# Loads in three groups, and tile 0's expert centring and recurrent keys moved beside its group products

## The chip, the cores and the metric

The kernel runs on one core of a Trainium2 chip. The metric is device time in microseconds (us) of one launch, from outside the program; the median of several runs counts. A core has five engines that run their own instruction streams and meet only at semaphores: TensorE (PE, matmuls into PSUM banks), VectorE (DVE, elementwise and reductions), ScalarE (ACT, activations and copies), GpSimd (POOL) and SyncE (SP, which here issues all transfers). Sixteen DMA engines move the data that SP's queue hands to them.

## What is computed

Eight rows of 2048 byte ids pass through one layer of a small language model, all in float32, with a width of 64. `_layernorm` is a plain normalization.

```python
# 1. tokens: 32 Fourier bins of each row, one phase per position, a two-layer net
signal = byte_ids / 127.5 - 1.0
X = fft(signal)[:, :32]
feats = [abs(X) * freq, sin(angle(X) + shift(pos)), cos(angle(X) + shift(pos))]   # cut to 64 features
h = gelu(layer_norm(feats @ w1 + b1) * gamma + beta) @ w2 + b2
# 2. attention: o = layer_norm(_layernorm(h)); qkv = o @ slow_W.T, 8 heads of 32
q, k, rk = sum_norm(elu(q) + 1), sum_norm(elu(k) + 1), softmax(rk)
W += (beta * (v - W k)) k^T ; z = W q                     # a delta rule, per position
R += (rbeta * (rv - R rk)) rk^T ; hs = z + R softmax(hs)  # a recurrence over rows
h = h + _layernorm(h) + hs @ out_W.T
# 3. 16 experts, the best two of each token mixed, a normalization
x = _layernorm(h)
top, idx = top_k(x @ gate_w + gate_b, 2)
moe = sum(softmax(top) * (relu(x @ w1e + b1e) @ w2e + b2e)[idx])
h = h + _layernorm(x + moe) * gamma + beta
```

The scan runs over the eight rows of the batch, so that all 2048 positions are independent of each other in it.

## The kernel before

The 2048 positions are cut into sixteen tiles of 128, one position per partition; each tile holds all eight rows. The work has a setup, an encoder, and an iteration per tile.

**Setup.** SP issues 31 loads in a row (`load`, L383, called from L386 on), each adding to the one semaphore `loaded`: ids, the Fourier table `dft` (128 rows of 12,288 bytes), four pieces of the first layer's weights `w1ext`, `freq`, then the phase table `phase` (97 rows of 9,216 bytes), the identity, encoder vectors and weights, slow_W twice, out_W, and the attention's and the experts' weights. DVE, PE and ACT each begin with a wait for all 31. Then PE computes the Fourier bins (L1022), which DVE turns into eight scaled copies of the first layer, `wb` (L569 to L593). PE meanwhile transposes slow_W (L1029), ACT copies and sorts it (L1339, L1349). Then PE makes the mean over the input rows of all expert weights, in four groups of two products (L1034, L1035), and of the gate (L1036, L1037), and DVE subtracts them (L599, L602), as a part of its stage `setup`. PE's first product of the encoder, `hidden(0)` (L1048), waits for the end of that stage.

**Encoder.** Eight pairs of tiles: PE products (L1048), ACT squares (L1362), DVE sums and a Newton square root (L610 to L619), PE transposes (L1055), ACT's gelu (L1372), PE's second layer (L1066). DVE then writes the tokens into `h_all` (L626). All tiles pass through it before the first iteration begins.

**Before iteration 0.** DVE runs `front(0)`, `front(1)` (normalizations, L519 to L656) and `elu(0)` (L666, L669). PE and ACT form the keys and queries of tile 0 (`keys`, L1128; L1422, L1424), then the work of the list `BESIDE` for tile 0: values `v` for eight rows, recurrent values `rv` in pairs (L1096), and the group products `gram` in four units (L1159). The PSUM banks `ring_ps` are handed round in an order written out by hand (`ring_order`, `RING`, `fill`): the position of an item in it tells PE and ACT which of two banks it has, and which count to wait for.

**Group products.** The 128 positions are cut into groups of eight; a unit multiplies keys against keys and queries for a quarter of them. ACT copies a unit's four banks into the bounce buffer `gram` (which lies in `exT`; L1436, L1438), SP moves it with eight transfers into the DRAM scratch `gram_rows` (L430), and ACT's copies of the next unit wait until these have landed (`gram_moved`). After the fourth unit SP waits for all of them and loads the scratch back as `raw`, one row per position, with eight transfers (L436).

**Iteration 0** on DVE, in this order: `mix` (reciprocals, L679 to L693; it waits for `raw`), `dot` (L702, L705), `delta` (14 small steps, L776, L781), `rk_prep` (L723, L726), two steps of `elu(1)`, `rk_sum` (after ACT's exponential, L1454; L734 to L743), `init` (L713, L715), `r_dot` (15 steps, L755 to L762), `r_delta` (13 small steps), and then the recurrence `rec` in two halves of the heads, woven together, from L819 on. PE, in the same iteration: four `rk` pairs (L1096), `o_turned(1)` (L1104), the keys of tile 1, then the sums of the recurrence (L1223), with the items of `BESIDE` for tile 1 between them. From iteration 1 on the experts of the tile before run beside the recurrence (POOL L487, PE L1266, L1280, ACT L1479); iterations 2 to 13 are a loop on every engine.

Of the kernel before, what the change touches and what calls it, by code (L numbers as in the profile page):

```python
# [17 lines left out]
P = 128  # L18
ROWS, T = 8, 2048
NT = T // P  # L20
# [75 lines left out]
RING = {-1: ring_order(False, False, True), 0: ring_order(False, True, True), NT - 1: ring_order(True, True, False),  # L96
# [4 lines left out]
STEPS = dict(setup=20 + RSQRT + ROWS + 8, encode=9 + RSQRT, front=NORM + 6 + RSQRT, mix=6, dots=2, elu=5, rkprep=2, rksum=4, rdots=15,  # L101
# [7 lines left out]
def fill(t, what, i=0):  # L109

    start = len(RING[-1]) + len(RING[0])
# [72 lines left out]
def build(nc, x, freq, tw1, tb1, tgam, tbet, tw2, tb2, slow, outw, lng, lnb, gw, gate_bias, fw1, fb1, fw2, fb2,  # L184
          fgam, fbet, dft_d, phase_d, ident_d, rank_d, out):
    ctx = ExitStack()
    with ctx:
# [15 lines left out]
        token_ps = [vec_ps, y_ps]  # L203

# [70 lines left out]
        gram_rows = nc.dram_tensor("gram_rows", (GRAMS, ROWS, HALF_GRAMS, H * SLOTS), F32, kind="Internal").ap()  # L275
        hb = sb("hb", [P, ROWS, D])
# [40 lines left out]
        loaded = sem("loaded")  # L317
# [38 lines left out]
        gram_moved = sem("gram_moved")  # L356
        raw_loaded = sem("raw_loaded")
# [3 lines left out]
        N_LOADS = 31  # L361
# [17 lines left out]
        def _(sp):  # L379
            n = [0]  # L380

            def load(dst, src):
                sp.dma_start(dst, src).then_inc(loaded, 16)  # L383
                n[0] += 1

            load(ids, x.rearrange("b (p c) -> p b c", c=TC))  # L386
            load(dft, dft_d)
            load(w1ext[0:BINS], tw1[BINS:2 * BINS, :])
            load(w1ext[BINS:2 * BINS], tw1[BINS:2 * BINS, :])
            load(w1ext[2 * BINS:3 * BINS], tw1[0:BINS, :])  # L390
            load(w1ext[3 * BINS:FEATS], row(tb1))
            load(fb, col(freq))
            load(phase, phase_d)
            load(ident[:], ident_d)
            load(gam_enc, col(tgam))
            load(bet_enc, col(tbet))
            load(w2e, tw2)
            load(b2e, row(tb2).broadcast_to([P, D]))
            load(slow_raw[:, :, 0, :], slow.rearrange("(c p) d -> p c d", p=SLOW_CHUNK))
            load(slow_raw[:, :, 1, :], slow.rearrange("(c p) d -> p c d", p=SLOW_CHUNK))  # L400
            load(outw_raw, outw)
            for half in (0, D):
                load(lngb[half:half + D, 0:1], col(lng))
                load(lngb[half:half + D, 1:2], col(lnb))
# [610 lines left out]
        def _(pe):  # L1015
# [279 lines left out]
            def iteration(t):  # L1295
# [3 lines left out]
                for i in range(ROWS // 2):  # L1299
                    pair(t, "rk", i, RKC)  # L1300
# [291 lines left out]
```

## Time and profile before

| | us |
|---|---|
| median of 3 runs | 2781.18 (2780.07 to 2790.58) |
| the profiled execution | 2799.92 |
| its span, first to last instruction | 2798.0 |
| DVE busy | 2305.6 (82%) |
| PE busy | 1962.4 (70%) |
| ACT busy | 900.4 (32%) |
| POOL busy | 377.7 (13%) |
| mean granted clock of TensorE | 0.817 of 2.4 GHz |

The profile is one execution. An engine's busy time is a sum over stages that have different limits, so it doesn't say what an edit in one stage is worth. That is read from the chain of waits (the work that ended last, followed back from the end, so that each piece was released by the one before it), from the timeline of an engine in the stage, and from the idle time in front of an instruction, which stands in square brackets with what ended it.

### The profile page before, as it was taken

What the parts mean: (1) busy time and instruction counts of PE and PEld (TensorE: products, weight loads), DVE (VectorE), ACT (ScalarE), POOL (GpSimd) and SP (SyncE); (2) the same over time, 40 slices, a digit from 0 to 9 for tenths busy, and PEclk for the clock granted to TensorE, in tenths of its full rate; (3) what the DMA queues carried; (4) which work ended last, traced back from release to release, by engine and by line L of the source; (5) the groups of instructions that cost most, each with busy time, mean ns of one, the idle gap of its engine ahead of it and who ended that gap; (6) DMA issues with size and microseconds to landing.
All of it is one profiled execution on the core that took longest, in us unless ns stands there. A gap on an engine that the chain in (4) does not pass through costs nothing.

```text
span 2798.0 us, 42675 instructions
## 1 busy us (share of the span) xinstructions
PE 1962.4 (70%) x13746; PEld 1204.3 (43%) x13746; DVE 2305.6 (82%) x5152; ACT 900.4 (32%) x1920; POOL 377.7 (13%) x261
## 2 busy tenths in 40 slices
PE   1784376858685867768685858778686858686665
PEld 1452262626354443526263534536263534535251
DVE  0473889899898989888898989798888979798971
ACT  0343223333342323233333424232333324242212
POOL 0000002020120303020201102030202102030302
PEclk9895597979696988879697979688696969788787
DMA  3000002021111202020211111020201101020202
GB/s 74 0 0 8 8 16 61 16 54 28 32 39 28 51 16 64 19 61 21 54 28 32 40 35 44 15 64 19 61 21 47 35 25 44 14 65 17 65 1 69
DMA packets 101067, 97.36 MB, mean 35 GB/s; under 512 B 38878, under 2 KB 67839, under 8 KB 100609
## 3 DMA queue, kind: packets, MB, share of 16 engines
q1 hardware_dynamic: 100834, 94.33, 13.1%
q8 instruction: 137, 2.24, 0.3%
q14 instruction: 96, 0.79, 0.1%
HBM read 80.64 MB, written 13.63 MB: 34 GB/s over the span
## 4 chain that ended last, share of the span: by engine, by line
DVE 53%; PE 23%; issue 13%; ACT 6%; SPq 3%; DMA 1%; DVEq 0%; POOL 0%; ACTq 0%; POOLq 0%
PE h_ps L1223 6%; DVE prod L839 6%; DVE hs L755 6%; DVE zprod L819 5%; DVE rdots L759 5%; DVE qd L843 4%; DVE prod L858 4%; PE ring_ps L1096 3%; DVE hs L795 2%; SPq L383 2%; PE ring_ps L1128 2%; PE vec_ps L1195 2%; PE l_pair L1266 2%; PE y_ps L1280 1%; PE ring_ps L1183 1%
## 5 line engine op out<-in xcount | busy, mean ns | idle before, releaser
L487 POOL TENSOR_TENSOR gx<-xT,gb 128x512 f32<-128x512 f32 x256 | 377.0, 1475 | 2400.6 <-DMA gb<-g_rows 1798.2
L1223 PE MATMUL h_ps<-prod,ident 128*128 128x128 f32 x2304 | 323.5, 300 | 160.5 <-DVE prod L858 160.5
L1266 PE MATMUL l_pair<-gx,w 64*128 64x512 f32 x1024 | 325.9, 713 | 104.5 <-POOL gx L487 60.0
L1223 PEld LDWEIGHTS h_ps<-prod,ident 128*128 128x128 f32 x2304 | 300.5, 211 | 184.5 <-DVE prod L858 181.8
L1479 ACT ACTIVATE hT<-l_pair 128x1024 f32<-128x1024 f32 x256 | 263.3, 1028 | 301.7 <-PE l_pair L1266 301.6
L1223 PE MATMUL h_ps<-zprod,ident 128*128 128x128 f32 x2304 | 304.3, 288 | 29.6 <-DVE zprod L819 26.4
L1223 PEld LDWEIGHTS h_ps<-zprod,ident 128*128 128x128 f32 x2304 | 278.9, 199 | 85.2 <-issue 45.5
L1280 PE MATMUL y_ps<-hT,w 128*64 128x512 f32 x1024 | 290.8, 648 | 0.1
L839 DVE TENSOR_TENSOR prod<-rk,eh 128x384 f32<-128x384 f32 (+6 forms) x224 | 237.6, 1102 | 15.0 <-ACT eh L1521 13.4
L1096 PE MATMUL ring_ps<-slowT,oT 64*128 64x256 f32 (+1 forms) x768 | 203.6, 496 | 65.3 <-ACT v L1401 38.0
L1266 PEld LDWEIGHTS l_pair<-gx,w 64*128 64x128 f32 x1024 | 89.2, 204 | 267.8 <-issue 225.4
L843 DVE TENSOR_REDUCE qd<-prod 128x12 f32<-128x384 f32 (+6 forms) x224 | 201.9, 942 | 0.0
L819 DVE TENSOR_TENSOR zprod<-dots,u 128x128 f32<-128x128 f32 (+7 forms) x256 | 198.6, 815 | 2.9 <-PE h_ps L1223 1.3
L1521 ACT ACTIVATE eh<-eh 128x128 f32<-128x128 f32 x224 | 69.6, 311 | 400.8 <-DVE eh L870 399.2
L1128 PE MATMUL ring_ps<-oT,slowT 64*128 64x512 f32 x256 | 125.2, 1071 | 100.2 <-ACT kqT L1424 78.3
L1096 PEld LDWEIGHTS ring_ps<-slowT,oT 64*128 64x128 f32 x768 | 109.8, 223 | 183.1 <-issue 79.8
L858 DVE TENSOR_TENSOR prod<-ru,qd 128x128 f32<-128x128 f32 (+7 forms) x256 | 183.2, 757 | 0.0
L755 DVE TENSOR_TENSOR hs<-rk 128x1792 f32<-128x1792 f32 (+6 forms) x112 | 166.8, 1489 | 4.9
L1436 ACT COPY exT<-l_pair 128x512 f32<-128x512 f32 x128 | 68.7, 589 | 233.4 <-DMA gram_rows<-exT 151.3
L759 DVE TENSOR_REDUCE rdots<-hs 128x56 f32<-128x1792 f32 (+6 forms) x112 | 136.6, 1220 | 3.8
L1280 PEld LDWEIGHTS y_ps<-hT,w 128*64 128x64 f32 x1024 | 52.2, 139 | 201.6 <-issue 198.8
L945 DVE TENSOR_TENSOR cen<-y_ps,xf 128x512 f32<-128x512 f32 x16 | 11.1, 692 | 133.0 <-PE y_ps L1292 133.0
(194 smaller groups left out, 2946.6 us busy)
## 6 DMA issues: line engine op xcount, KB each, us to landing
gb<-g_rows SPq DMA_DIRECT2D x256, 256.0 KB, 3.9
gram_rows<-exT SPq DMA_DIRECT2D x512, 16.0 KB, 1.8
raw<-gram_rows SPq DMA_DIRECT2D x128, 64.0 KB, 2.3
out_h<-h_all SPq DMA_DIRECT2D x16, 256.0 KB, 2.8
kqT<-in_dft SPq DMA_DIRECT2D x1, 1536.0 KB
w<-in_L_ffn_w SPq DMA_DIRECT2D x3, 512.0 KB
g_rows<-gT SPq DMA_DIRECT2D x16, 64.0 KB, 1.5
prod<-in_phase SPq DMA_DIRECT2D x1, 873.0 KB
```

The costliest lines, as they stand in the source:

```text
L487: pool.tensor_tensor(gx[e % 2][:], xT[:], gb[slot][:, e % CHUNK, :], ALU.mult).then_inc(gx_ready, 1)
L755: a.did(V.tensor_tensor(rprod[:, :, 0:m, :], rk[:, :, i + 2:, :], rk[:, :, i + 1:i + 2, :].broadcast_to([P, H, m, DH]), ALU.mult))
L759: a.did(V.tensor_reduce(rdots[:, :, i, i + 1:], rprod[:, :, 0:m, :], AX, ALU.add))
L819: a.did(V.tensor_tensor(zprod[:, hh, 0:m, :], dots[:, hh, 0:m, ROWS + i].unsqueeze(3).broadcast_to([P, HH, m, DH]), u[:, hh, 0:m, :], ALU. ...
L839: a.did(V.tensor_tensor(p_[:, :, 0:m + 1, :], rk[:, hh, 0:m + 1, :], eh_.unsqueeze(2).broadcast_to([P, HH, m + 1, DH]), ALU.mult))
L843: a.did(V.tensor_reduce(qd_[:, :, 0:m + 1], p_[:, :, 0:m + 1, :], AX, ALU.add))
L858: a.did(V.tensor_tensor(p_[:, :, 0:m, :], ru[:, hh, 0:m, :], qd_[:, :, 1:m + 1].unsqueeze(3).broadcast_to([P, HH, m, DH]), ALU.mult))
L1096: return T_.matmul(ps[:, at:at + n], oT[half:half + D, r // 2, :], slowT[half:half + D, c0:c0 + n], start=True, stop=True)
L1223: mm = T_.matmul(h_ps[half][:, 0:HH * DH], ident[:], src[:, half * HH:(half + 1) * HH, j, :], start=(j == 0 and not last), stop=(j == m - ...
L1266: mm = T_.matmul(l1_ps[a], w1[rows, e, :], gx[e % 2][rows, :], start=True, stop=True)
L1280: mm = T_.matmul(y_ps[a * D:(a + 1) * D, :], w2[:, e, :], hT[e % 2][:, a, :], start=(e == 0), stop=(e == E - 1), skip_group_check=True)
L1479: S.activation(hT[e % 2][:], l1_pair[:], ACT.Relu).then_inc(hT_ready, 1)
```

## The change

The change has five parts.

- **Loads.** One semaphore per group: `loaded[0]` for seven loads (ids, dft, w1ext, freq), `loaded[1]` for fourteen (identity, slow_W, out_W, the phase table as 96 partitions and one, the encoder's rest, lngb), `loaded[2]` for eleven (rank, gate, experts, last normalization). DVE and PE begin after group 0; PE's transposes, ACT's start and the end of DVE's setup wait for group 1.
- **Centring of the experts.** It leaves the setup. PE makes the products (`ffn_centre`) in iteration 0, one group after each unit of group products, into h_ps[0], h_ps[1], vec_ps and h_ps[0] again; the fourth group waits for the first step of DVE's new stage `ffnset`, which subtracts them and is run after `r_dot(0)`.
- **Group products of tile 0.** They are taken out of the items before iteration 0 and put behind its `rk` pairs. Two bounce buffers are used in turn there (`gram` in exT, `gram2` in u), with a second semaphore, `first_moved`.
- **Order of DVE.** In iteration 0 `rk_prep`, `rk_sum`, `r_dot` and `ffn_set` run after the first step of `mix` and before its wait for `raw`. In all iterations `mix` takes the reciprocal of `be` before that wait. `elu(0)` is woven into `front(1)`.
- **Order of ACT.** In iteration 0 the copies of the group products and, after the first of them, the exponential of the recurrent keys come before `o_taken(1)`.

```diff
+GRAM0 = [("gram0", i) for i in range(8)]
-RING = {-1: ring_order(False, False, True), 0: ring_order(False, True, True), NT - 1: ring_order(True, True, False),
+RING = {-1: [one for one in ring_order(False, False, True) if one[0] != "gram"],
+        0: OWN + GRAM0 + ring_order(False, False, True), NT - 1: ring_order(True, True, False),
         NT: ring_order(True, False, False)}
...
+    if isinstance(t, int) and t == -1 and what == "gram":
+        t, what = 0, "gram0"
...
+        centre_ps = [h_ps[0][:], h_ps[1][:], vec_ps[:], h_ps[0][:]]
...
+        gram2 = u[:].rearrange("p h s d -> p (h s d)").rearrange("p (n j m) -> p n j m", n=GROUP, j=PER_UNIT)
+
+        def moved(t, n):
+            return min(n, MOVES // 2) if is_first(t) else t * MOVES - MOVES // 2 + n
+
+        def bounce(t, unit):
+            return gram2 if is_first(t) and unit % 2 else gram
...
-            load(fb, col(freq))
-            load(phase, phase_d)
-            load(ident[:], ident_d)
...
+            load(fb, col(freq), 0)
+            load(ident[:], ident_d, 1)
+            load(slow_raw[:, :, 0, :], slow.rearrange("(c p) d -> p c d", p=SLOW_CHUNK), 1)
+            load(slow_raw[:, :, 1, :], slow.rearrange("(c p) d -> p c d", p=SLOW_CHUNK), 1)
+            load(outw_raw, outw, 1)
+            load(phase[0:FEATS - 1], phase_d[0:FEATS - 1], 1)
+            load(phase[FEATS - 1:FEATS], phase_d[FEATS - 1:FEATS], 1)
...
                         sp.dma_start(gram_rows[2 * n:2 * n + 2, :, PER_UNIT * u:PER_UNIT * (u + 1), :].rearrange(
-                            "a s j m -> (a s) (j m)"), gram[n::GROUP, n].rearrange("p j m -> p (j m)")
-                            ).then_inc(gram_moved, 16)
-                sp.wait_ge(gram_moved, t * MOVES + MOVES)
+                            "a s j m -> (a s) (j m)"), bounce(t, u)[n::GROUP, n].rearrange("p j m -> p (j m)")
+                            ).then_inc(first_moved if is_first(t) and u % 2 else gram_moved, 16)
+                sp.wait_ge(gram_moved, moved(t, MOVES))
+                if is_first(t):
+                    sp.wait_ge(first_moved, MOVES // 2)
...
-            dve.wait_ge(loaded, 16 * N_LOADS)
+            dve.wait_ge(loaded[0], 16 * LOADED[0])
...
-            dve.wait_ge(ffn_centred, 5)
-            for c in range(4):
-                part = w1[:, 4 * c:4 * c + 4, :].rearrange("p e f -> p (e f)")
-                a.did(V.tensor_tensor(part, part, centred[c], ALU.subtract))
...
+            dve.wait_ge(loaded[1], 16 * LOADED[1])
+            a.did(V.tensor_reduce(head_sum[:], ident[:].rearrange("p (c d) -> p c d", d=DH), AX, ALU.add))
             a.close()
...
+            def ffn_set():
+
+                a = stage("ffnset", 0)
+                dve.wait_ge(loaded[2], 16 * LOADED[2])
+                for c in range(4):
+                    part = w1[:, 4 * c:4 * c + 4, :].rearrange("p e f -> p (e f)")
+                    dve.wait_ge(ffn_centred, 1 + c)
+                    a.did(V.tensor_tensor(part, part, centre_ps[c], ALU.subtract))
+                dve.wait_ge(ffn_centred, 5)
...
                 a.did(V.tensor_scalar(be[:], be[:], 1.0, None, ALU.add))
+                a.settle()
+                a.did(V.reciprocal(br[:], be[:]))
+                yield
                 dve.wait_ge(raw_loaded, t * LOADS + LOADS)
                 a.did(V.reciprocal(ik[:], raw[:, 0, :, 0:ROWS]))
-                a.settle()
-                a.did(V.reciprocal(br[:], be[:]))
...
                 if first:
-                    run(chain(mix(t), dot(t), changes))
+                    mixing = mix(t)
+                    run(islice(mixing, 1))
                     run(rk_prep(t))
+                    run(rk_sum(t))
+                    run(r_dot(t))
+                    ffn_set()
+                    run(chain(mixing, dot(t), changes))
                     run(islice(keys, 2))
-                    run(rk_sum(t))
...
-                run(chain(init(t), r_dot(t), r_delta(t)))
+                run(chain(init(t), () if first else r_dot(t), r_delta(t)))
...
-            run(front(1))
-            run(elu(0))
+            second = front(1)
+            weave(elu(0), second, 6)
+            run(second)
...
-            pe.wait_ge(loaded, 16 * N_LOADS)
-
-            pe.wait_ge(setup_steps, 7)
+            pe.wait_ge(loaded[0], 16 * LOADED[0])
+            pe.wait_ge(setup_steps, 6)
...
+            pe.wait_ge(loaded[1], 16 * LOADED[1])
             for c in range(SLOW_CHUNKS):
...
+            def ffn_centre(c):
+
+                if c == 0:
+                    pe.wait_ge(loaded[2], 16 * LOADED[2])
+                    pe.wait_ge(token_stored, NT)
+                if c == 3:
+                    pe.wait_ge(v_did["ffnset"], 1)
+                some = (b1_row, b1_row2)[c // 2][:, 512 * (c % 2):512 * (c % 2) + 512]
+                T_.matmul(centre_ps[c], mean_of, w1[0:D, 4 * c:4 * c + 4, :].rearrange("p e f -> p (e f)"), start=True, stop=False)
+                T_.matmul(centre_ps[c], minus_of, some, start=False, stop=True).then_inc(ffn_centred, 1)
+                if c == 3:
+                    T_.matmul(y_ps[:, 0:E], mean_of, gate_w[0:D], start=True, stop=False)
+                    T_.matmul(y_ps[:, 0:E], minus_of, gate_b, start=False, stop=True).then_inc(ffn_centred, 1)
...
                     pair(t, "rk", i, RKC)
+                if first:
+                    for u in range(UNITS):
+                        ahead(0, "gram", u)
+                        ffn_centre(u)
                 if not last:
                     o_turned(t + 1)
...
-            act.wait_ge(loaded, 16 * N_LOADS)
+            act.wait_ge(loaded[1], 16 * LOADED[1])
...
-                wait(act, gram_moved, t * MOVES + 16 * GROUP * u)
+                if is_first(t):
+                    wait(act, first_moved if u % 2 else gram_moved, 16 * GROUP * (u // 2))
+                else:
+                    act.wait_ge(gram_moved, moved(t, 16 * GROUP * u))
...
                 rk_taken(t)
+                if first:
+                    for u in range(UNITS):
+                        ahead_taken(0, "gram", u)
+                        if u == 0:
+                            rk_exps(0)
```

The two lists before iteration 0, PE's and ACT's, leave out the items named `gram` in the same way.

## Rows read from the trace of the kernel before

**Rows 1.** Chain of waits, 0 to 330 us: start us, us, what

```profile
56.37 3.19 DMA gamb<-in_L_ffn_beta
...
60.28 10.38 PE vec_ps L1022 x64
...
90.36 2.00 PE h_ps L1035 x2
...
93.53 2.48 DVE w L599 x4
...
96.35 3.78 PE l_pair L1048 x4
```

**Rows 2.** Stretches: length, busy PE to POOL, granted clock, DMA share, GB/s

```profile
0.00:8.00 8.00, 0.00 (x0) 0.00 (x0) 1.07 (x5) 0.00 (x0) 0.73 (x5) 1.00 0.65 213
...
35.00:36.00 1.00, 0.00 (x0) 0.00 (x0) 0.00 (x0) 0.00 (x0) 0.00 (x0) 1.00 0.07 28
...
44.00:45.00 1.00, 0.00 (x0) 0.00 (x0) 0.00 (x0) 0.00 (x0) 0.00 (x0) 1.00 0.94 212
```

**Rows 3.** Timeline of the setup, DVE and ACT: start us, us, what

```profile
75.17 2.54 DVE L593 TENSOR_SCALAR kqT<-rv 97x128 f32<-97x128 f32 x8
...
76.67 1.84 ACT L1349 COPY slowT<-ru 128x256 f32<-128x256 f32 x7
...
94.03 0.41 ACT L1357 COPY hs<-prod 97x256 f32<-97x256 f32 x1
```

**Rows 4.** Line L1048, PE: durations in ns, least, median, most

```profile
L1048 PE MATMUL l_pair<-kqT,hs x32: 592/1061/1222, 96.3 to 189.1; 97*128 97x512 f32 x32
```

**Rows 5.** Two more stretches: encoder's start, tile 0's keys

```profile
104.00:133.00 29.00, 21.36 (x62) 14.06 (x63) 14.93 (x41) 8.16 (x12) 0.00 (x0) 0.59 0.00 0
...
217.00:244.00 27.00, 16.93 (x36) 7.46 (x36) 15.15 (x41) 13.29 (x28) 0.00 (x0) 0.50 0.00 0
```

**Rows 6.** The chain of waits again, tile 0's group products

```profile
244.15 0.48 PE l_pair L1159 x2
...
246.22 1.05 ACT exT L1436 x2
...
272.02 1.07 ACT exT L1436 x2
...
278.45 1.79 DMA gram_rows<-exT
```

**Rows 7.** Timelines of PE and ACT behind the group products

```profile
275.78 8.24 PE L1096 MATMUL ring_ps<-slowT,oT 64*128 64x256 f32 x24
...
284.12 1.09 PE L1104 MATMUL ring_ps<-ident,onorm 128*128 128x128 f32 x4
...
294.10 0.62 ACT L1424 ACTIVATE kqT<-ring_ps 128x512 f32<-128x512 f32 x1
```

**Rows 8.** DVE's timeline from the raw rows to tile 0's recurrence

```profile
287.33 0.55 DVE L681 RECIPROCAL ik<-raw 128x64 f32<-128x64 f32 x1 [10.60 <-DMA raw<-gram_rows]
...
295.33 2.29 DVE L723 TENSOR_REDUCE rkm<-rk 128x64 f32<-128x2048 f32 x1
...
299.98 2.36 DVE L666 SCALAR_TENSOR_TENSOR kqT<-exT,kqT 128x1024 f32<-128x1024 f32 x2
...
305.71 2.29 DVE L713 TENSOR_TENSOR u<-v,ub 128x2048 f32<-128x2048 f32 x1
...
310.24 2.02 DVE L755 TENSOR_TENSOR hs<-rk 128x1792 f32<-128x1792 f32 x1
...
327.84 0.69 DVE L762 TENSOR_TENSOR rdots<-rdots,nrb 128x512 f32<-128x512 f32 x1
...
332.07 0.49 DVE L819 TENSOR_TENSOR zprod<-dots,u 128x128 f32<-128x128 f32 x2
```

**Rows 9.** The page's part 4: the chain that ended last, by engine

```profile
DVE 53%; PE 23%; issue 13%; ACT 6%; SPq 3%; DMA 1%; DVEq 0%; POOL 0%; ACTq 0%; POOLq 0%
```

**Rows 10.** Span and mean granted TensorE clock

```profile
core 0: 2798.0 us, clock 0.817
```

More of the change, by code:

```diff
@@ L360, in build @@
         block = ctx.enter_context(nc.Block())
-        N_LOADS = 31
+        LOADED = [7, 14, 11]
         def row(a):
@@ L379, in _ @@
         def _(sp):
[L380 to L391, printed above, removed]
-            load(fb, col(freq))
@@ L393, in _, with load @@
-            load(phase, phase_d)
-            load(ident[:], ident_d)
[L395 to L401, printed above, removed]
+            def load(dst, src, group):
+                sp.dma_start(dst, src).then_inc(loaded[group], 16)
+                n[group] += 1
@@ new lines, in _ @@
+            n = [0] * len(LOADED)
+            load(ids, x.rearrange("b (p c) -> p b c", c=TC), 0)
+            load(dft, dft_d, 0)
+            load(w1ext[0:BINS], tw1[BINS:2 * BINS, :], 0)
+            load(w1ext[BINS:2 * BINS], tw1[BINS:2 * BINS, :], 0)
+            load(w1ext[2 * BINS:3 * BINS], tw1[0:BINS, :], 0)
+            load(w1ext[3 * BINS:FEATS], row(tb1), 0)
+            load(fb, col(freq), 0)
+            load(ident[:], ident_d, 1)
+            load(slow_raw[:, :, 0, :], slow.rearrange("(c p) d -> p c d", p=SLOW_CHUNK), 1)
@@ L404, in _ @@
[L404 to L405 removed]
+                load(lngb[half:half + D, 0:1], col(lng), 1)
+                load(lngb[half:half + D, 1:2], col(lnb), 1)
+            load(rank[:], row(rank_d).broadcast_to([P, E]), 2)
             for half in (0, D):
[L407 to L409 removed]
@@ L417, in _ @@
+            load(gate_b, row(gate_bias), 2)
+            load(b1_row, row(fb1[0:E // 2].rearrange("e f -> (e f)")), 2)
+            load(b1_row2, row(fb1[E // 2:E].rearrange("e f -> (e f)")), 2)
+            load(w2[:], fw2.rearrange("e f h -> f e h"), 2)
+            load(gamb[:, 0, :], row(fgam).broadcast_to([P, D]), 2)
+            load(gamb[:, 1, :], row(fbet).broadcast_to([P, D]), 2)
+            assert n == LOADED, n
             sp.wait_ge(b2_cleared, 1)
@@ L657, in front @@
                 a.close()
+            def ffn_set():
[6 more added lines that the diff above has]
+                dve.wait_ge(ffn_centred, 5)
+                for half in range(GROUPS):
+                    rows = slice(half * D, (half + 1) * D)
+                    a.did(V.tensor_tensor(gate2[rows, half * E:(half + 1) * E], gate_w[rows], y_ps[rows, 0:E], ALU.subtract))
+                a.close()
             def elu(t):
@@ L1319, in _ @@
                 keys(0, p)
-            for one in sum(BESIDE, []):
-                ahead(0, *one)
+            for what, k in sum(BESIDE, []):
+                if what != "gram":
+                    ahead(0, what, k)
             iteration(0)
@@ L1417, in keys_taken @@
                 else:
-                    wait(act, gram_moved, t * MOVES)
+                    wait(act, gram_moved, moved(t, 0))
                 for a in range(2):
@@ L1538, in _ @@
                 keys_taken(0, p)
-            for one in sum(BESIDE, []):
-                ahead_taken(0, *one)
+            for what, k in sum(BESIDE, []):
+                if what != "gram":
+                    ahead_taken(0, what, k)
             iteration(0)
```

38 lines of the change are left out of this document (11 added, 27 removed).

## The prediction

> **What bounds the kernel now.** I read the page first: the loops over sixteen token tiles fill most of the span, and nothing that the change touches there costs time. The edits lie in three stages that run once, before the recurrence of tile 0, so I then read the chain of waits over the first 330 us, the DMA and clock tables by stretch, and the timelines of single engines. The reader is to see three things.
>
> First, no compute engine works until 60 us. DVE's first step on loaded data and PE's transform both wait for the sum of all 31 loads, whose last lands at 56.37 + 3.19 = 59.56 us; PE starts at 60.28 [rows 1]. But in the first 8 us the DMA engines ran at 213 GB/s, and afterwards at 28 GB/s and 7% busy, which is one engine of sixteen [rows 2]: 8 us times 213 GB/s is 1.70 MB, and the first six loads with freq (ids 66 KB, dft 1573 KB, the rows of w1ext 49 KB) are 1.69 MB. The stretch at 28 GB/s is the phase table: 97 rows of 9216 bytes are 894 KB, and 894 / 28 = 32 us. What comes behind on the queue waits for it.
>
> Second, between the bins (PE from 60.28) and the first hidden product (96.35) lies 36.07 us, of which PE spends up to 93.5 on centring products at 2.00 us each, and DVE then 2.48 us and a little more on subtracting them [rows 1]. The work that the hidden product really needs ends earlier: DVE's eight scaled copies at 75.17 + 2.54 = 77.71, ACT's sorts at 76.67 + 1.84 = 78.51, and its phase copy, which waits in ACT's order behind PE's, is 0.41 us [rows 3].
>
> Third, tile 0's group products: four units, one after the other through a single bounce buffer, from 244.15 to the raw rows at 287.3, where DVE had idled [rows 6, 8]. After it DVE alone works until the recurrence starts at 332.07 [rows 8], and much of that (recurrent keys) doesn't read the raw rows.
>
> **The change part by part.** All times below are on the clock of the trace of before; gains are then added.
>
> *Loads.* Nothing of group 0 stands behind the phase table any more. Its data was through by 8 us [rows 2]; the last load took 3.19 us from its issue's start to landing, and its packets were the queue's last, so I add 1.2 us for completion: 9.2 us. PE followed the landing by 0.72 us, of which one of three DVE steps stays: 9.6 us (bounds 8.6 and 11.5). **Gain 60.28 - 9.6 = 50.7 us.** Group 1 must be in when PE ends the transform, 10.38 us later [rows 1], at 20.0. It holds slow_W (663 KB; the 212 GB/s of the stretch that moved it [rows 2] make 3.1 us), the phase rows (885 KB; 96 of them in place of 97) and about 200 KB more. No row shows a 96-row load. The nearest, the 128-row loads of the first 8 us, ran at 213 GB/s over all; from the other side, one engine's 28 GB/s. I take 213, as 96 is a multiple of the sixteen engines like 128, and 97 is not: 4.2 us. With 1 us for the rest, 8.0 + 8.3 + 1.2 = 17.5 us, hidden by 2.5 us. Without that cover every us of lateness costs one.
>
> *Centring leaves the setup.* From PE's start, ACT's sorts end after 78.51 - 60.28 = 18.2 us; outw's copy (no more than the phase copy's 0.41; I take 0.3) and the phase copy follow: 19.0 us. DVE is done after 17.4 and a head_sum, so ACT is the last. **Gain 36.1 - 19.0 = 17.1 us.** The encoder behind it is unedited: 0 us, with one open term, the clock. From 104 to 133 it was granted 0.59 on average with 21.4 us of PE work [rows 5]; if the higher level came at once there, up to 21.4 x 0.41 = 8.8 us are saved, and as much is lost if the lower level lasts that much longer. Centring no longer precedes it, so the moment may shift; I take 0 and keep 9 us on both sides.
>
> *Front and keys of tile 0.* elu(0) is woven into front(1). PE and ACT alternate on four key pairs there and end where they did; nobody waits for front(1) until much later: 0 us.
>
> *Tile 0's group products.* Before, the first unit started at 244.15, with v4 to v7, rv and rk placed between and behind the units. Now these come first. Four v projections: one pair of the 24 instructions takes 8.24 / 6 = 1.37 us [rows 7], a v is a little over half of a pair's columns, so 0.7 to 1.4 us each; I take 1.2 with the last-key product: 4.8 us. Then the six pairs of rv and rk, 8.24 us. With ACT's last copy rk is there at 244.15 + 4.8 + 8.2 + 0.4 = 257.6, **13 us later than the first unit of before**.
>
> From there PE runs a unit (246.22 - 244.15 = 2.07 us [rows 6]) and a centring group (two products, 4.0 us [rows 1]) in turn: 6.1 us. SP needs less: after the copies (about 2.1 us from 272.02) its eight transfers are issued between 274.1 and 278.45 [rows 6], 4.4 us. With two bounce buffers ACT no longer waits for the landing, so PE sets the pace: unit 3 at 257.6 + 18.3 = 275.9, copies from 278.0. From copies to landing took 278.45 + 1.79 - 272.02 = 8.2 us [rows 6], from there to the raw rows 287.33 - 280.24 = 7.1 [rows 6, 8]: raw rows at 293.3, **6 us later than before**. ACT's exponential of the keys stands behind unit 0's copies and before unit 1's; it fits into the centring product.
>
> In that time DVE does what it did afterwards: rk_prep 299.98 - 295.33 = 4.65, the exponential's wait (it lay within the two elu steps, 2.36), rk_sum 305.71 - 302.34 = 3.37, and r_dot 328.53 - 310.24 = 18.29 (15 steps, the first and the last shown) [rows 8]: 257.6 + 28.7 = 286.3. Then ffn_set: its first subtraction (2.48 / 4 = 0.62) frees the bank on which PE's fourth centring product waits. That wait is new; queued behind it on PE are o_turned(1) and the keys of tile 1. Product and gate rows take 4.0 + 1.2 us [rows 1]: PE is free at 292.1, DVE at 292.6, still before the raw rows.
>
> What is late next: the raw path gives mix, dot and delta, 295.33 - 287.33 = 8.0 us, at 301.3 at the latest, and with two elu steps 303.7. The key path: from o_turned to the second key pair took 294.72 - 284.12 = 10.6 us [rows 7], so 292.1 + 10.6 + 1.2 (elu) = 303.9. The two end together; I take 303.9. init (310.24 - 305.71 = 4.53) and r_delta (332.07 - 328.53 = 3.54) follow [rows 8]: the recurrence starts at 312.0 instead of 332.07. **Gain 20.1 us.** Bounds: 14 (units at 8.2 us, as if ACT still waited for landings) and 25 (PE at the higher clock).
>
> *The loops.* mix(t) now settles after its first step and takes one step more, woven into the tail; a few tenths of a us over 15 tiles at most. Ring positions and counts of the loops stay: 0.
>
> *Clock in the group stage.* The centring product is slow at both places: 2.00 us [rows 1], and the first products after it still took over 1.06 us against 0.59 at best [rows 4], after 17 us of matmuls back to back. The stretch 217 to 244 was granted 0.50, the 1.2 GHz level [rows 5]. So I keep 2.00 us.
> The Trainium skill (TensorE: Matmul & The Clock Gate, Part 1: The HAM clock gate) says that sustained matmul activity lifts the clock to 2.4 GHz. By that rule centring and units would run at about half their time, and the rival below would hold; the trace does not agree for the centring of before.
>
> **Sum.** 50.7 + 17.1 + 20.1 = 87.9 us. The profiled execution, 2799.92 us with a span of 2798.0, becomes 2712.0. The median, 2781.18, is 18.7 us shorter than the profiled one, which I put down to its loops; the stages run once, so the same 87.9 us go off: **2693 us**.
>
> **Rivals.**
> (a) PE reaches the higher clock beside the group products. A unit and its centring take 3 us, SP's 4.4 become the pace, and the fourth product ends 2.6 us earlier with faster keys behind: the recurrence starts some 5 us earlier, 2688. For: PE is busy nearly without a pause there. Against: the rows above. 0.10. The rule of the Trainium skill named above (TensorE: Matmul & The Clock Gate) would give this case.
> (b) The units stay at 8.2 us each, because SP or ACT is held in a way that I do not see. Raw rows 6.3 us later, 299.6; then the raw path alone counts: 299.6 + 8.0 + 2.4 + 8.1 = 318.1, third gain 14, 2699. 0.10.
> (c) The split does not spread the phase table, so that the change doesn't do what it says. At 28 GB/s it lands at about 8 + 3 + 32 + 1 = 44 instead of being hidden at 20: 24 us lost, 2717. Against: every load whose rows are a multiple of sixteen ran fast. 0.06.
> (d) Slower than before: TensorE's clock. The setup loses 17 us of matmuls, and all later PE work is shifted against whatever grants the clock. PE holds 23% of the chain [rows 9], 644 us at a mean clock of 0.817 [rows 10]; at a mean c this part grows by 644 x (0.817 / c - 1). It eats the 88 us where c falls below 0.72. Against: nothing in the loops changes. 0.03.
>
> **How the numbers follow.** The forecast has 0.70, with its own range of 2680 to 2706 (encoder's clock 9 us, landing 2 us, group stage 4 us, the runs' own spread). With (a) and (b) inside, 2676 to 2714 leaves out (c), (d) and the forecast's tails, under 2 in 10. A measurement of this kernel can tell about 0.5%, 14 us, from no change. Only (d), or a loss of 74 us that none of these steps allows, brings it there: faster 0.95, same 0.02, slower 0.03.
>
> **What would show each step.** Right: PE's transform starts at 9 to 11 us; the phase load lands before 20 us; the first hidden product comes 19 us after the transform; DVE ends r_dot before the raw rows land; counted from the first hidden product, the raw rows come after 197 us (before: 287.33 - 96.35 = 191.0) and the recurrence after 215.7 (before: 235.7). Wrong: a wait of ACT or PE for group 1; an idle DVE of more than 3 us between ffn_set and the raw rows; PE standing at the fourth centring product while DVE waits for tile 1's keys for long; the granted clock of the loops away from 0.82.

## The result, and the profile after

| | before | forecast | changed kernel |
|---|---|---|---|
| median of the first series, us | 2785.88 (4 runs, 2780.07 to 2793.23) | | 2703.22 (4 runs, 2696.18 to 2721.88) |
| ratio of the first series | | | 0.9712 [0.9655, 0.977] |
| median of a second series, us | 2797.0 (17 runs) | | 2708.53 (6 runs, 2695.41 to 2716.77) |
| ratio of the second series | | | 0.9708 [0.9661, 0.9755] |
| profiled execution and its span, us | 2799.92, 2798.0 | 2712.0 (execution) | 2721.88, 2720.1 |
| TensorE's mean granted clock in it | 0.817 | | 0.809 |

The medians differ by 82.7 us in the first series and by 88.5 in the second; the forecast was 87.9. Two of the 17 runs of before, 2812.54 and 2815.98 us, count as slow and are left out of the ratios; without them the second difference is 86.7. The absolute forecast was 2693, ten below the first median: five of it lie in a median of before of 2785.88 in place of 2781.18, five in the gain.

Totals scatter from run to run, by 39 us in 15 runs of before and by 26 in ten of the changed kernel, so the steps are better read at landmarks of the profiled executions, counted from the start of the span:

| start of | before, us | after, us |
|---|---|---|
| PE's transform | 60.28 | 9.67 |
| first hidden product | 96.35 | 28.52 |
| last tokens written (`h_all`) | 205.98 | 138.57 |
| `rk_prep` | 295.33 | 189.49 |
| first use of the raw rows | 287.33 | 225.18 |
| recurrence of tile 0 | 332.07 | 243.55 |

The recurrence starts 332.07 - 243.55 = 88.5 us earlier: 50.6 at PE's start, 36.07 - 18.85 = 17.2 in the setup behind it, 0.4 lost in the encoder, and 126.1 - 105.0 = 21.1 between the tokens and the recurrence. The chain of waits of the changed kernel shows it (start, duration, what):

```profile
3.71 5.56 DMA rv<-in_L_tok_freq_bands
9.67 10.38 PE vec_ps L1049 x64
...
28.52 3.75 PE l_pair L1069 x4
...
138.57 0.70 DVE h_all L635
...
186.09 2.76 PE ring_ps L1117 x8
188.87 0.59 ACT rk L1485
...
217.98 0.70 DVE w L675
218.73 2.07 PE h_ps L1318 x2
220.80 2.00 PE h_ps L1319 x2
...
223.87 1.06 PE ring_ps L1125 x4
...
234.46 1.22 DVE kqT L689
...
243.55 0.49 DVE zprod L842 x2
```

In place of the chain of before [rows 1] it begins with the last load of group 0, landed at 9.27. Centring is gone between the transform and the first hidden product. Behind the `rk` copy at 188.87 the chain runs over PE's fourth centring group (218.73) and the keys of tile 1, as forecast, and not over the raw rows.

The queue of SP (start, time in issue, line, transfer):

```profile
4.53 3.60 SPq L395 DMA_DIRECT2D u<-in_L_attn_slow_W  x2
...
10.14 0.90 SPq L395 DMA_DIRECT2D prod<-in_phase  x2
...
14.70 0.60 SPq L395 DMA_DIRECT2D lngb<-in_L_attn_ln_b  x1
...
24.76 0.43 SPq L395 DMA_DIRECT2D gamb<-in_L_ffn_beta  x1
...
193.81 4.92 SPq L444 DMA_DIRECT2D gram_rows<-exT  x8
199.74 5.46 SPq L444 DMA_DIRECT2D gram_rows<-u  x8
205.73 4.90 SPq L444 DMA_DIRECT2D gram_rows<-exT  x8
211.67 4.91 SPq L444 DMA_DIRECT2D gram_rows<-u  x8
218.29 5.16 SPq L452 DMA_DIRECT2D raw<-gram_rows  x8
```

All 32 loads are issued by 25.2 us, and nothing takes the place of the slow stretch of before [rows 2]. The units of group products follow each other every 5.9 to 6.0 us, alternating between the two buffers; SP needs 4.9 to 5.5 of that.

Stretches of the changed kernel (window and its length, busy us of PE, weight loads, DVE, ACT and POOL, granted clock, DMA share, GB/s): the loads, the group products, the rest up to the recurrence, and three single iterations of the loops, which are for later.

```profile
8.00:16.00 8.00, 6.33 (x40) 6.36 (x41) 1.02 (x5) 0.00 (x0) 0.00 (x0) 1.00 1.03 200
...
189.50:218.00 28.50, 19.83 (x268) 9.44 (x268) 25.71 (x22) 10.12 (x17) 0.00 (x0) 0.50 0.08 20
218.00:243.50 25.50, 14.50 (x28) 4.84 (x28) 18.94 (x43) 9.04 (x17) 0.00 (x0) 0.50 0.07 22
...
774.00:924.10 150.10, 109.67 (x825) 66.97 (x825) 137.77 (x309) 52.74 (x114) 24.14 (x16) 0.86 0.14 39
1082.10:1238.70 156.60, 117.20 (x825) 71.45 (x825) 138.56 (x309) 52.85 (x114) 23.68 (x16) 0.80 0.14 37
1701.70:1862.20 160.50, 120.22 (x825) 74.93 (x825) 138.79 (x310) 52.76 (x114) 23.72 (x16) 0.78 0.14 36
```

DVE is busy for 25.7 of 28.5 us while the group products are made and moved, where it idled before [rows 8]. Its timeline around the new waits (in brackets the idle time before, and what ended it):

```profile
217.98 1.28 DVE L675 TENSOR_TENSOR w<-w,h_ps 128x512 f32<-128x512 f32 x2
...
222.84 0.69 DVE L675 TENSOR_TENSOR w<-w,h_ps 128x512 f32<-128x512 f32 x1 [2.97 <-PE h_ps L1319]
...
225.18 0.55 DVE L707 RECIPROCAL ik<-raw 128x64 f32<-128x64 f32 x1 [0.91 <-DMA raw<-gram_rows]
...
234.46 1.22 DVE L689 SCALAR_TENSOR_TENSOR kqT<-exT,kqT 128x1024 f32<-128x1024 f32 x1 [1.05 <-ACT kqT L1464]
```

and PE's, with its first transpose of the setup:

```profile
19.90 0.60 PE L1057 MATMUL ring_ps<-ident,u 108*128 108x108 f32 x2
...
218.73 2.07 PE L1318 MATMUL h_ps<-w,gx 64*128 64x512 f32 x2 [9.29 <-DVE w L675]
```

DVE reaches the raw rows 0.91 us before they land: the moved work fills the time almost exactly. The transposes follow the transform with no wait for group 1. The new wait of PE is plain: 9.29 us in which it stands at the fourth centring group until DVE frees a bank.

### The profile page after: what moved, and what is told of

The parts are those of the page before. It is cut to its first block, busy times and chain, and to the rows that moved or that the text cites. A ratio compares the mean times of both kernels' runs of the same rounds, so it can differ in the third digit from the quotient of the medians.

```text
span 2720.1 us, 42666 instructions
## 1 busy us (share of the span) xinstructions
PE 1973.7 (73%) x13746; PEld 1216.2 (45%) x13746; DVE 2298.1 (84%) x5152; ACT 898.5 (33%) x1920; POOL 378.7 (14%) x261
## 4 chain that ended last, share of the span: by engine, by line
DVE 52%; PE 24%; issue 14%; ACT 7%; DMA 2%; SPq 1%; DVEq 0%; ACTq 0%; POOL 0%; POOLq 0%
PE h_ps L1244 6%; DVE hs L778 5%; DVE prod L862 5%; DVE zprod L842 5%; DVE rdots L782 5%; DVE qd L866 4%; DVE prod L881 4%; PE ring_ps L1117 4%; DVE hs L818 2%; PE vec_ps L1216 2%; PE ring_ps L1149 2%; PE l_pair L1287 2%; PE y_ps L1301 1%; PE ring_ps L1204 1%; DVE ru L738 1%
## 5 line engine op out<-in xcount | busy, mean ns | idle before, releaser
L1117 PE MATMUL ring_ps<-slowT,oT 64*128 64x256 f32 (+1 forms) x768 | 203.1, 501 | 50.9 <-ACT v L1441 38.3
L778 DVE TENSOR_TENSOR hs<-rk 128x1792 f32<-128x1792 f32 (+6 forms) x112 | 158.6, 1416 | 4.9
```

The costliest lines, as they stand in the source:

```text
L778: a.did(V.tensor_tensor(rprod[:, :, 0:m, :], rk[:, :, i + 2:, :], rk[:, :, i + 1:i + 2, :].broadcast_to([P, H, m, DH]), ALU.mult))
L1117: return T_.matmul(ps[:, at:at + n], oT[half:half + D, r // 2, :], slowT[half:half + D, c0:c0 + n], start=True, stop=True)
```

## The experiments

Each kernel is the changed one with one edit, unless told otherwise. What is compared is the landmark that the edit reaches first, and the time between two landmarks behind it, since the encoder between them, edited in none, took 104 to 110 us. The single edits were executed once each, so their totals are left aside. The time from the last tokens (`h_all`) to the recurrence is steady: in four executions in which nothing of that stage differs from the changed kernel it took 104.96 to 104.98 us.

**The phase table whole, in its place in group 1** (is it the split, or only the grouping?):

```diff
-        LOADED = [7, 14, 11]
+        LOADED = [7, 13, 11]
...
-            load(phase[0:FEATS - 1], phase_d[0:FEATS - 1], 1)
-            load(phase[FEATS - 1:FEATS], phase_d[FEATS - 1:FEATS], 1)
+            load(phase, phase_d, 1)
```

> The changed kernel with its phase table loaded in one transfer of 97 partitions again; everything else stays. Theory: the table is moved by one DMA engine at 28 GB/s, so it lands at about 8 + 3 + 32 + 1 = 44 us; PE's slow_W transposes wait for group 1 until then, and the first hidden product comes 8.8 us later at 53 instead of 28.5: the recurrence of tile 0 starts 24 us later, at 268 instead of 243.6. Rival: the grouping alone took the loads off the path and the split is decoration; then the recurrence stays at 243.6, within 1 us.

Measured: the transform starts at 9.77, the first hidden product at 57.50 and the recurrence at 272.5, which is 28.9 us late. PE's timeline, two DMA stretches, SP's queue and the chain of waits:

```profile
48.87 0.62 PE L1056 MATMUL ring_ps<-ident,u 108*128 108x108 f32 x2 [28.71 <-DMA lngb<-in_L_attn_ln_b]
```

```profile
18.00:34.00 16.00, 2.15 (x14) 2.06 (x13) 5.93 (x30) 0.00 (x0) 0.00 (x0) 1.00 0.09 30
...
44.00:47.00 3.00, 0.00 (x0) 0.00 (x0) 0.00 (x0) 0.00 (x0) 0.00 (x0) 1.00 0.87 181
```

```profile
10.27 0.42 SPq L395 DMA_DIRECT2D prod<-in_phase  x1
10.73 9.43 SPq L395 DMA_DIRECT2D rv<-in_L_tok_gamma  x1
20.20 2.72 SPq L395 DMA_DIRECT2D rv<-in_L_tok_beta  x1
```

```profile
35.18 13.64 DMA lngb<-in_L_attn_ln_b
```

The 97-row load moves at 30 GB/s with a DMA share of 0.09, as before [rows 2]; as 96 rows and one it is gone in the stretch at 200 GB/s. The Trainium skill (DMA: Bandwidth & Descriptors, "Why a DMA increments its semaphore by 16 and not by 1") says that a transfer uses the largest number of engines up to 16 that divides the slowest dimension of both its sides, so sixteen for 96 rows and one for 97; the runs agree. The price is 29 us and not 24. The slow stretch, and by it the table, is through at about 44 us, as expected. But PE waits for all of group 1, and its small loads stand behind the table on the queue: the first is held in its issue for 9.43 us, most of the next ones for 2.7 each, and the last, whose issue begins at 35.18, lands at 48.82. What delays that landing by almost 5 us more, when the stretch from 44 to 47 already runs at 181 GB/s, is not shown.

**DVE's first wait for all three groups** (what is the grouping worth alone?):

```diff
-            dve.wait_ge(loaded[0], 16 * LOADED[0])
+            for group in range(3):
+                dve.wait_ge(loaded[group], 16 * LOADED[group])
```

> The changed kernel, but DVE's first step on loaded data waits for all three groups, so that PE's transform waits for all 32 loads again; the phase table stays split. Theory: with the split the last load is issued at 25 us and lands at about 28, so PE starts at 28.5 instead of 9.7, and the recurrence of tile 0 starts 18.8 us later, at 262.4. Of the 50.6 us that PE's start moved, the split then gave 32 and the grouping 19. Rival: grouping gives nearly all of it, because the sum of all loads stays near 60 us whatever one table does; PE would start near 60 and the recurrence near 294.

```profile
27.56 0.23 DVE L586 TENSOR_SCALAR rv<-rv 128x128 f32<-128x128 int32 x1 [25.59 <-DMA gamb<-in_L_ffn_beta]
```

Above is DVE's first step on loaded data in that kernel's timeline. PE starts at 27.94 and the first hidden product at 46.8, both 18.3 us late, near what was expected. Of the 50.6 us at PE's start the split and the new order alone bring 60.28 - 27.94 = 32.3, and the grouping the other 18.3. The recurrence came only 12.5 us late, since the encoder took 104.3 us in this execution and 110.1 in the changed kernel's; e3 and e4 show the same scatter of the encoder (108.8 and 104.8).

**Centring back in the setup**, on PE behind the transposes and on DVE at the end of `setup`, the rest of the change kept:

```diff
+            pe.wait_ge(loaded[2], 16 * LOADED[2])
+            for c in range(4):
...
+                T_.matmul(ps, mean_of, w1[0:D, 4 * c:4 * c + 4, :].rearrange("p e f -> p (e f)"), start=True, stop=False)
+                T_.matmul(ps, minus_of, some, start=False, stop=True).then_inc(ffn_centred, 1)
...
-                    ffn_set()
...
-                        ffn_centre(u)
```

> The changed kernel with the experts' centring back in the setup, behind PE's slow_W transposes, and its subtractions at the end of DVE's stage setup; the groups of loads and the order of tile 0 stay. Theory: PE makes the products from 28 (the last load of group 2) to 45.5, DVE subtracts until 48.3, the first hidden product comes at 48.5 instead of 28.5 (20 us later). Beside the group products PE then has no 4 us between units: the units follow at SP's pace of about 5.6 us instead of 6.0, the raw rows come 1.2 us earlier, and without the wait for the fourth product the keys of tile 1 are early; the recurrence starts about 2.5 us sooner after the encoder. Net 17 to 18 us later, near 261. Rival: the centring beside the group products is not hidden but stretches that stage by its 17 us of PE time, so that putting it back costs nothing net (243 to 246).

PE's timeline of that kernel:

```profile
27.80 2.07 PE L1057 MATMUL l_pair<-w,gx 64*128 64x512 f32 x2 [1.96 <-DMA gamb<-in_L_ffn_beta]
...
47.86 2.93 PE L1071 MATMUL l_pair<-kqT,hs 97*128 97x512 f32 x3 [2.52 <-DVE gate L620]
```

The first hidden product comes at 47.9, 19.3 us late (1.96 of it PE's wait for group 2), and from the last tokens to the recurrence it takes 102.7 us in place of 105.0. So the move saves 19.3 in the setup and costs 2.3 beside the group products. A product of 512 columns takes 2.00 us at both places. Beside the group products the granted clock is 0.50; in the setup its record reads 1.00, but the equal duration speaks for the same lower level there.

**`rk_sum` and `r_dot` back behind the raw rows:**

```diff
                     run(rk_prep(t))
-                    run(rk_sum(t))
-                    run(r_dot(t))
                     ffn_set()
...
-                run(chain(init(t), () if first else r_dot(t), r_delta(t)))
+                run(chain(init(t), r_dot(t), r_delta(t)))
```

> The changed kernel with rk_sum and r_dot of tile 0 behind the raw rows, as before the change (rk_prep must stay ahead of them, since ACT's exponential stands in front of the second unit's copies). Theory: the 21.7 us of these two steps are no longer beside the group products; the fourth centring product no longer waits for them, so the keys of tile 1 are early and give back about 1 us: the recurrence starts 20.7 us later, near 264. Rival: the raw rows or the keys bound the stage and DVE's order is free; then it stays near 243.6.

DVE's timeline of that kernel:

```profile
220.78 0.55 DVE L707 RECIPROCAL ik<-raw 128x64 f32<-128x64 f32 x1 [10.41 <-DMA raw<-gram_rows]
...
238.06 2.02 DVE L778 TENSOR_TENSOR hs<-rk 128x1792 f32<-128x1792 f32 x1
```

From the last tokens to the recurrence it takes 125.8 us, 20.9 more than in the changed kernel. The work lies on the path again, while DVE idles 10.41 us for the raw rows. So the gain behind the last tokens, 21.1 us, hangs almost whole on this order of DVE.

**One bounce buffer for tile 0**, as before (and one semaphore for its transfers):

```diff
         def bounce(t, unit):
-            return gram2 if is_first(t) and unit % 2 else gram
+            return gram
```

> The changed kernel with one bounce buffer for tile 0's group products, so that each unit's copies wait for the landing of the unit before. Theory: a unit takes copies and transfers in a row again, 8.25 us instead of 6.0; the raw rows come 3 x 2.25 = 6.8 us later, and as the raw path now is the longer one, the recurrence starts 6 us later, near 249.5. Rival: PE's centring sets the pace of the units in any case; then nothing changes (243.6).

The chain of waits of that kernel alternates between a landing and ACT's copies, 8.8 us for the unit shown:

```profile
206.62 1.86 DMA gram_rows<-exT
208.50 1.07 ACT exT L1474 x2
...
215.40 1.86 DMA gram_rows<-exT
217.28 1.07 ACT exT L1474 x2
```

From the last tokens to the recurrence it takes 111.9 us, 6.9 more (6 expected), and the raw rows 8.1 later (6.8 expected).

**A free bank for the fourth centring group**, which takes PE's new wait away:

```diff
-        centre_ps = [h_ps[0][:], h_ps[1][:], vec_ps[:], h_ps[0][:]]
+        centre_ps = [h_ps[0][:], h_ps[1][:], vec_ps[:], y_ps[:]]
...
-                if c == 3:
-                    pe.wait_ge(v_did["ffnset"], 1)
```

(The gate's product goes to the bank l1_ps[0] instead, once ACT has copied the last unit.)

> The changed kernel, with the fourth centring product in y_ps and the gate's in a bank of l1 behind ACT's last copy, so that PE no longer waits for DVE's first subtraction. Theory: that wait (9.3 us of idle PE) hides behind the raw path, which ends only 1 us before the key path; PE is free at 216 instead of 223.8, the keys of tile 1 are in before DVE wants them, and the recurrence starts about 1 us sooner, near 242.6. Rival: the wait that the change adds is what bounds the stage, and its 7 to 9 us come back in full (236).

```profile
225.74 0.55 DVE L707 RECIPROCAL ik<-raw 128x64 f32<-128x64 f32 x1 [5.03 <-DMA raw<-gram_rows]
```

PE no longer stands, but DVE's timeline now shows 5.03 us of idle time at the raw rows, and the stretch from the last tokens to the recurrence takes 104.5 us, 0.5 less (1 expected). The 9.29 us cost nearly nothing, because the raw rows are late at the same place.

**The four `rv` pairs behind the fourth unit**, into that wait of PE, since before the units they hold up `rk` and all behind it:

```diff
-        0: OWN + GRAM0 + ring_order(False, False, True), NT - 1: ring_order(True, True, False),
+        0: OWN + GRAM0 + RV0 + ring_order(False, False, True), NT - 1: ring_order(True, True, False),
...
                         ahead(0, "gram", u)
+                        if u == UNITS - 1:
+                            for i in range(ROWS // 2):
+                                ahead(0, "rv", i)
                         ffn_centre(u)
```

> The changed kernel with the four pairs of recurrent values (rv) of tile 0 taken from before the rk pairs and the group products to the place between the fourth unit and the fourth centring product, where PE stood idle for 9.3 us. Theory: rk and the units come four pairs (about 5.5 us) earlier, and the rv pairs fit into the idle time: the recurrence starts 5 to 5.5 us sooner, near 238. Rival: the work only changes its place; what PE gains ahead of the units it loses in front of the keys of tile 1, and the start stays within 1 us.

PE's timeline of that kernel, then DVE's:

```profile
203.75 2.56 PE L1120 MATMUL ring_ps<-slowT,oT 64*128 64x256 f32 x8 [1.73 <-ACT u L1487]
...
211.32 2.07 PE L1321 MATMUL h_ps<-w,gx 64*128 64x512 f32 x2 [2.26 <-DVE w L678]
```

```profile
217.63 0.55 DVE L710 RECIPROCAL ik<-raw 128x64 f32<-128x64 f32 x1 [0.77 <-DMA raw<-gram_rows]
```

The wait at the fourth group falls from 9.29 to 2.26 us, the raw rows land earlier with the units, and the stage takes 98.6 us: 6.4 less (5 to 5.5 expected). The keys `rk`, on which DVE and the units start, come 44.6 us after the last tokens in place of 50.9. The four pairs are about 5.5 us of PE's time (16 of the 24 instructions that took 8.24 us [rows 7]); most of the other 0.9 were two waits of PE for ACT's copies between `v` and `rv`, of 0.58 and 0.18 us, which are gone.

**Both of the last two edits together**, executed once, then timed:

> Both edits of the two runs before in one kernel: rv pairs behind the fourth unit, and the fourth centring product in a bank of its own. Theory: the rv pairs now stand in PE's order ahead of the keys of tile 1 without an idle time to hide in, but the keys still come in before the raw path ends; the raw path alone counts: 5.5 + 1 = 6.5 us sooner than the changed kernel, near 237. Rival: the keys are late again by the rv pairs, and it ends like the run with rv late alone (238).

> The kernel with rv late and the fourth centring product in its own bank, timed. Theory: it keeps the changed kernel's gain and adds the 7.5 us that its first look showed between the encoder's end and the recurrence (97.4 us against 104.9): 95 us less than before, ratio 0.966, and 0.997 to the changed kernel, which a measurement can hardly tell. Rival: what it gains before the recurrence is lost in the first iterations, where its rv and keys stand closer to the recurrence's own work; then it equals the changed kernel.

```profile
213.69 0.55 DVE L710 RECIPROCAL ik<-raw 128x64 f32<-128x64 f32 x1 [3.90 <-DMA raw<-gram_rows]
...
230.94 0.49 DVE L845 TENSOR_TENSOR zprod<-dots,u 128x128 f32<-128x128 f32 x2
```

The stage takes 97.4 us, 7.6 less than in the changed kernel (6.5 expected), and DVE's timeline names the raw rows as what is late next (3.90 us). The median was 2693.81 us (6 runs, 2680.56 to 2708.43), a ratio to before of 0.9674 [0.9625, 0.9722]. That is the best version, 14.7 us below the changed kernel's median in the same series, but the intervals of the two overlap: the totals don't tell them apart, the landmarks do. Most of the difference goes with the clock that the runs drew. The runs of before go from 2770.47 at a mean granted clock of 0.831 to 2809.62 at 0.813, so 2.2 us per 0.001; the six runs of this kernel had 0.8197 on average, the ten of the changed kernel in both series 0.8152, which by that slope, an estimate, makes 10 of the 12.9 us between their means (2694.3 and 2707.2). How much of the 7.6 us reaches the total stays open.

**The edit of `mix` alone, in the kernel before**, and **the changed kernel again**:

```diff
                 a.did(V.tensor_scalar(be[:], be[:], 1.0, None, ALU.add))
+                a.settle()
+                a.did(V.reciprocal(br[:], be[:]))
+                yield
                 dve.wait_ge(raw_loaded, t * LOADS + LOADS)
                 a.did(V.reciprocal(ik[:], raw[:, 0, :, 0:ROWS]))
-                a.settle()
-                a.did(V.reciprocal(br[:], be[:]))
```

> The kernel before with one edit: mix takes the reciprocal of be ahead of its wait for the raw rows, as in the changed kernel, in all sixteen tiles. Theory: nothing in the loops changes; an iteration takes 150 us where TensorE was granted 0.86 and 157 where it was granted 0.80, the same as in the kernel before, and the ratio to it is 1.000, within the interval. Rival: the added step and its settling make the loops slower, and this is the 11 us by which the fourteen iterations of the changed kernel's profile were longer than those of before: then iterations at the same granted clock are 0.8 us longer, and the ratio is 1.004.

> The changed kernel once more, unaltered, to measure its gain in more runs and to see its loops a second time. Theory: the recurrence of tile 0 starts 88.5 us sooner than before, within 6 us for the encoder's clock; the fourteen iterations take other lengths than in the first profile, in step with their granted clock, so that the loops differ by 10 us or more between two executions of one program; the gain is 80 to 95 us, ratio 0.966 to 0.971. Rival: the loops of the changed kernel are slower as a rule, by the 11 us of the first profile; then its iterations at the same granted clock are longer than those of before, and the gain is 78, ratio 0.972.

The edit of `mix` gave 2794.28 us (12 runs), a ratio of 1.0006 [0.9967, 1.0045]: no change. That interval still holds the rival's 1.004; single iterations speak against it: 149.6 to 150.3 us at a granted clock of 0.86 and 156.7 to 157.3 at 0.80, against 149.7 to 150.4 and 156.9 to 157.2 in the kernel before. The changed kernel, run again, gave the second series above; its recurrence starts at 243.29, within 0.3 us of the first profile.

What the loops do without any edit is seen in single iterations. In the profiled execution of before, three iterations at three levels of the mean clock (columns as above):

```profile
557.20:707.20 150.00, 106.22 (x818) 64.48 (x817) 139.09 (x310) 52.49 (x114) 23.97 (x16) 0.86 0.15 39
...
1321.60:1478.80 157.20, 117.15 (x825) 71.23 (x825) 139.24 (x309) 52.90 (x114) 23.19 (x16) 0.80 0.14 37
...
1781.30:1939.70 158.40, 118.64 (x825) 73.47 (x825) 138.27 (x309) 52.89 (x114) 24.00 (x16) 0.78 0.14 36
```

They stand beside the three of the changed kernel, and the pairs match: 150 us at 0.86, 157 at 0.80, 158 to 160 at 0.78, with DVE busy for 138 to 139 us in each. (The first row of before lacks a few records of PE.)

## Why the prediction was right or wrong, step by step

**Loads: held.** PE starts at 9.67 (forecast 9.6) and finds group 1 in place: its transposes start at 19.90 with no wait. The first two experiments show both halves of the reason, the split and the grouping. PE waits for all of group 1 in front of these transposes, so the phase rows had landed by 19.9, as forecast; by how much sooner isn't shown.

**Centring leaves the setup: held.** 17.2 us against 17.1, and the first hidden product 18.85 us after the transform's start against 19.0. The step put back costs 19.3, of which 1.96 is a wait for group 2's loads.

**Front and keys of tile 0: held.** PE's `v` products start 29.87 us after the last tokens in both kernels. The weaving of `elu(0)` and the new order of ACT were not undone singly.

**Tile 0's group stage: held, by the two paths that were named.** Counted from the first hidden product, the raw rows come after 196.7 us (forecast 197) and the recurrence after 215.0 (215.7). PE takes 6.0 us per unit and centring group (forecast 6.1). `r_dot` ends, the first subtraction frees the bank, and PE goes on, in the order of the working; counted so, each of these points lies within 0.7 us of it. One sign of being wrong showed in part: PE stood 9.29 us at the fourth group, but DVE waited for tile 1's keys for 1.05 us only. The stage was put together from four terms that separate runs measured: DVE's order gains 20.9 us, the second buffer 6.9, centring beside the units costs 2.3, PE's new wait 0.5. They overlap, so they aren't a sum of the 20.7 us gained behind the first hidden product.

**The rival of the split that doesn't spread: fell, and its price was mis-sized.** It said that the table would land at about 44 and cost 24 us; undone, the transposes started at 48.87 and 29 us were lost. The step that failed took the table's landing, 8 + 3 + 32 + 1, for that of the group. The slow stretch did end at about 44; the small loads behind it, part of the same group, were not counted, and the last of them landed at 48.82.

**The rival of the units at 8.2 us: fell**, with units every 5.9 to 6.0 us. With one buffer it came out as 8.8 us in the stretch shown, and 6.9 us were lost, near the 6.1 that this rival gave.

**The rival of the higher clock in the group stage: fell.** The granted clock was 0.50 through 189.5 to 243.5, the 1.2 GHz level, although PE was busy without a pause from the first unit to the fourth, and a centring product took 2.00 us:

```profile
189.60:209.40 19.80, 19.80 (x268) 9.41 (x268) 17.41 (x12) 8.07 (x13) 0.00 (x0) 0.50 0.07 18
```

The Trainium skill's rule that sustained matmul activity lifts the clock (TensorE: Matmul & The Clock Gate, Part 1: The HAM clock gate) is the case of this rival, 2688 us; this stage did not follow it.

**The rival of the slower loops: fell**, with 0.809 in the profiled execution, far from the 0.72 at which it decides. But loops that differ with their clock are there in small, and this is the step of the prediction that missed: it set the loops at 0 us when it went from one profiled execution, 2799.92, to another, 2712.0. That one measured 2721.88. From the recurrence to the end the two took 2465.9 and 2476.6 us; the fourteen iterations of the loops alone took 10.9 us more, at the lengths that their clocks give. That the change shifted the clock is not shown: behind the recurrence's start the profiled executions of the changed kernel, of its edits and of its repetition took 2437.7 to 2482.6 us, on both sides of the 2465.9 of before. On average over more executions this part, estimated as each span less the kernel's one profiled landmark, is 2789.7 - 332.1 = 2457.6 us in 15 runs of before and 2705.4 - 243.5 = 2461.9 in ten of the changed kernel; single runs scatter by more than these 4 us. So the runs show no clear cost in the loops, but 0 was wrong for two single executions, by 10.6 us, which the range had under the runs' spread.

**The encoder's clock.** The open term of 9 us was real: the same instructions took 104.3 us at a mean granted clock of 0.90 and 110.1 at 0.86. That it came to 0.4 between the two executions that the forecast compares is luck.

**What the prediction passed over:** its own terms gave PE's wait at the fourth centring group (286.9 against 278.0, 9 us), and the four `rv` pairs, about 5.5 us of PE's time which nobody needs before `init`, behind the raw rows, stood in front of the units. Put into that wait, they gave 6.4 us.

## What to carry to other kernels

Work that doesn't read a transfer belongs in front of the wait for it on the engine that waits. Here that order alone was worth 21 us, and a second buffer 7, since then the producer sets the pace and not the landing. Before a group of loads is priced, look for the one whose row count doesn't divide among the engines, and count what stands behind it on its queue: it delays their issue and their landing, too. Where single executions differ by tens of us in an unedited loop, measure an edit of a stage that runs once at landmarks, and add the loops' own scatter to the range.

## What the runs showed of the hardware

The length of an iteration follows the granted clock although DVE is the engine that is busiest in it: 150, 157 and 158 to 160 us at 0.86, 0.80 and 0.78, in both kernels, and executions of one program differ by which of these they draw. Between the runs of before named above, 39 us apart, only the mean clock is on record. Through all of the group stage the clock stayed at 0.50, also in the 19.8 us in which PE was busy without a pause. And a slow load costs more than its own time: the ten small loads issued right behind it each stood between 1.0 and 9.4 us in their issue, where these took 0.35 to 0.60 with the load split.
